# A 16-headed state-space stage whose decay exponents come from memory by broadcast transfers, and a first normalisation folded into the next stage

## The diff under test

The bf16 parts, the pick and identity loads and the two matmuls a unit are gone. The running sums go to memory once in float32; SyncE then loads four units at a time (128 x 4 x 384 float32, each row sent to all partitions) into a ring of three, GpSimd adds the mask in place, and ScalarE takes the exponential in place. The two freed banks of PSUM go to scores (3 to 4) and to work (2 to 3). GpSimd's small tail operations stand between its masks. The first block is gone: its layer norm is folded into the first one of rwkv through the scaled variance, and x is loaded there pair by pair.

```diff
@@ -85,6 +85,18 @@
+    def find_scaled(self, dve, row_of, scale, shift):
+
+        for r in range(self.rows):
+            dve.bn_stats(self.parts[:, r, :], row_of(r))
+        dve.drain()
+        for r in range(self.rows):
+            dve.bn_aggr(self.moments[:, r, :], self.parts[:, r, :])
+        dve.drain()
+        dve.tensor_scalar(self.shifted[:], self.moments[:, :, 1], scale, shift, ALU.mult,
+                          ALU.add).then_inc(self.moments_ready, 1)
+        dve.drain()
+
...
-def prologue(core, x_dram):
...
-    RING, SCORES = 4, 3
+    QUAD, RING, SCORES = 4, 3, 4
+    QUADS = ALL // QUAD
     HALF_HEADS = HEADS // 4
+    sums_of = nc.dram_tensor("ssm_sums_of", (PAIRS, CH, EACH, 2, SPAN), F32, kind="Internal").ap()
...
-        parts, starts = sb("parts", [96, COUPLES, 2, SPAN], BF16), sb("starts", [P, COUPLES, PT, ROWS])
-        decay, mixer = sb("decay", [P, RING, SPAN]), sb("mixer", [P, 2 * EACH, SPAN])
+        ones_dt, starts = sb("ones_dt", [P, SEQ]), sb("starts", [P, PT, P])
+        decay, mixer = sb("decay", [P, RING, QUAD, SPAN]), sb("mixer", [P, 2 * EACH, SPAN])
...
-        dbank, gbank, ybank, work = core.bank[0:2], core.bank[2:5], core.bank[5], core.bank[6:8]
-        loads = 12
+        gbank, ybank, work = core.bank[0:4], core.bank[4], core.bank[5:8]
+        loads = 9
...
-                      11: [(i + 1, "turn_x", 0)], 14: [(i - 1, "turn_fresh", 0)]}.get(slot, [])
+                      12: [(i + 1, "turn_x", 0)], 15: [(i - 1, "turn_fresh", 0)]}.get(slot, [])
...
+            sp.wait_ge(cum_ready, 1)
+            home = sums_of.rearrange("i c e j k -> (i c e) j k")
+            rows = cum.rearrange("h (j t) -> h j t", j=2)
+            sp.dma_start(home[:, :, 0:SEQ], rows).then_inc(cum_kept, 16)
+            sp.dma_start(home[:, :, SEQ:SPAN], rows[:, :, P:SEQ]).then_inc(cum_kept, 16)
+            sp.wait_ge(cum_kept, 32)
+            for k in range(QUADS):
+                i, c, j, e = place(k * QUAD)
+                if k >= RING:
+                    sp.wait_ge(mixer_done, (k - RING + 1) * QUAD)
+                sp.dma_start(decay[:, k % RING],
+                             sums_of[i, c, e:e + QUAD, j, :].partition_broadcast(P)).then_inc(sums_in[k % RING], 16)
...
+            def mask(k):
+
+                if k < QUADS:
+                    pool.wait_ge(sums_in[k % RING], 16 * (k // RING + 1))
+                    diagonal = decay[:, k % RING, :, 0:SEQ].rearrange("p r (b k) -> p r b k", k=P)
+                    pool.tensor_tensor(diagonal, diagonal,
+                                       future[:].unsqueeze(1).unsqueeze(1).broadcast_to([P, QUAD, 2, P]),
+                                       ALU.add).then_inc(masked, 1)
+
+            pool.wait_ge(weights_in, 16 * loads)
             bend_x(0)
-            for i in range(PAIRS + 1):
-                if i > 0:
-                    root(i - 1)
-                    tail.of_branch.power(pool, i - 1)
-                if i + 1 < PAIRS:
-                    bend_x(i + 1)
-                if i > 0:
-                    tail.of_x.power(pool, i - 1)
+            mask(0)
+            mask(1)
+            for i in range(PAIRS):
+                for kk in range(UNITS // QUAD):
+                    mask(i * UNITS // QUAD + kk + 2)
+                    if kk == 2 and i > 0:
+                        root(i - 1)
+                    elif kk == 4 and i > 0:
+                        tail.of_branch.power(pool, i - 1)
+                    elif kk == 5:
+                        if i + 1 < PAIRS:
+                            bend_x(i + 1)
+                        if i > 0:
+                            tail.of_x.power(pool, i - 1)
+            root(PAIRS - 1)
+            tail.of_branch.power(pool, PAIRS - 1)
+            tail.of_x.power(pool, PAIRS - 1)
...
-            def fade(n):
-
-                i, c, j, e = place(n)
-                bank = dbank[n % 2]
-                wait_from(pe, decay_done, n - 1)
-                pe.matmul(bank[:, 0:SPAN], pick[:, (i % 2) * HEADS + c * EACH + e, :], parts[:, i // 2, j, :], start=True,
-                          stop=False)
-                pe.matmul(thirds(bank[:, 0:SEQ]), ident16[:], future[:].unsqueeze(1).broadcast_to([P, 2, P]),
-                          start=False, stop=True).then_inc(decay_up, 1)
-
             def two_units(n):
 
-                fade(n)
-                fade(n + 1)
...
-            pe.wait_ge(parts_ready, 1)
-            for q in range(COUPLES):
-                for t in range(PT):
-                    last = pe.matmul(ybank[:, (q * PT + t) * ROWS:(q * PT + t + 1) * ROWS],
-                                     parts[:, q, t // 2, (t % 2) * P:(t % 2 + 1) * P], unpick[:], start=True, stop=True)
+            pe.wait_ge(cum_ready, 1)
+            for t in range(PT):
+                last = pe.transpose(ybank[:, t * P:(t + 1) * P], cum[:, t * P:(t + 1) * P], core.ident[:])
...
-                act.wait_ge(decay_up, n + 1)
-                wait_from(act, mixer_done, n - RING + 1)
-                row = (i % 2) * HEADS + c * EACH + e
-                act.activation(from_first(decay[:, n % RING, :]), from_first(dbank[n % 2][:, 0:SPAN]), ACT.Exp,
-                               bias=starts[:, i // 2, 2 * j, row:row + 1])
-                act.activation(from_second(decay[:, n % RING, :]), from_second(dbank[n % 2]), ACT.Exp,
-                               bias=starts[:, i // 2, 2 * j + 1, row:row + 1]).then_inc(decay_done, 1)
+                act.wait_ge(masked, n // QUAD + 1)
+                row = (i * CH + c) * EACH + e
+                own = decay[:, n // QUAD % RING, n % QUAD, :]
+                act.activation(from_first(own), from_first(own), ACT.Exp, bias=starts[:, 2 * j, row:row + 1])
+                act.activation(from_second(own), from_second(own), ACT.Exp,
+                               bias=starts[:, 2 * j + 1, row:row + 1]).then_inc(decay_done, 1)
...
-            flat16 = part16[:].rearrange("h j t -> h (j t)")
-            for part in range(3):
-                dve.tensor_copy(flat16, cum)
-                dve.drain()
-                for q in range(COUPLES):
-                    to, of = slice(32 * part, 32 * part + ROWS), slice(q * ROWS, (q + 1) * ROWS)
-                    dve.tensor_copy(parts[to, q, :, 0:SEQ], part16[of])
-                    dve.tensor_copy(parts[to, q, :, SEQ:SPAN], part16[of, :, P:SEQ])
-                if part < 2:
-                    dve.tensor_tensor(cum, cum, flat16, ALU.subtract)
-                dve.drain()
-            dve.sem_inc(parts_ready, 1)
+            dve.sem_inc(cum_ready, 1)
...
+                        if slot == 13 and has_tail:
+                            fresh(i - 1)
                     elif slot == 8 and has_tail:
                         take_out(i - 1)
                     elif slot == 10 and has_tail:
                         tail.dve_stream(dve, i - 1)
-                    elif slot == 11 and more:
+                    elif slot == 12 and more:
                         spread_x(i + 1, 0)
-                    elif slot == 12 and has_tail:
-                        fresh(i - 1)
...
+            def load_x(i):
+                sp.dma_start(core.normed[:, i * PT:(i + 1) * PT, :],
+                             x_dram[2 * i:2 * i + 2].rearrange("b (h p) c -> p (b h) c", p=P)).then_inc(x_in[min(i, 2)], 16)
+
+            load_x(0)
+            sp.dma_start(pre_rows[:].rearrange("p a c -> p (a c)"),
+                         dram["rwkv_pre_rows"].partition_broadcast(P)).then_inc(rows_in, 16)
+            sp.dma_start(core.ident[:], dram["identity"]).then_inc(ident_in, 16)
+            for to, what in ((cols, "cols"), (low, "low"), (wide, "wide"), (high, "high")):
+                sp.dma_start(to[:], dram[f"rwkv_{what}"]).then_inc(weights_in, 16)
+            load_x(1)
             sp.dma_start(heads[:], dram["rwkv_heads"]).then_inc(heads_in, 16)
-            for to, what in ((cols, "cols"), (wide, "wide"), (low, "low"), (high, "high")):
-                sp.dma_start(to[:], dram[f"rwkv_{what}"]).then_inc(weights_in, 16)
-            sp.dma_start(pre_rows[:].rearrange("p a c -> p (a c)"),
-                         dram["rwkv_pre_rows"].partition_broadcast(P)).then_inc(weights_in, 16)
+            for i in range(2, PAIRS):
+                load_x(i)
...
-                pre.power(pool, i)
+                pre.power_shifted(pool, i)
...
-                pre.find_moments(dve, lambda r: core.normed[:, i * PT + r, :])
+                if i < 2:
+                    dve.wait_ge(x_in[i], 16)
+                else:
+                    dve.wait_ge(x_in[2], 16 * (PAIRS - 2))
+                pre.find_scaled(dve, lambda r: core.normed[:, i * PT + r, :], 1.0 + EPS, EPS * EPS)
+                if i == 0:
+                    dve.wait_ge(rows_in, 16)
...
-        prologue(core, dram["x"])
-        core.end_of_block()
```

(55 more changed lines are left out.)

## The program it belongs to

```python
x = L0_attn_x                                        # (16, 256, 128)
x = x + _layernorm(_L0_attn_ref(_layernorm(x), ...)) # starts with a layer norm of its own input
...
x = x + _layernorm(_L2_attn_ref(_layernorm(x), ...)) # the 16-headed stage
...
def _L2_attn_ref(u, W_in, conv_w, conv_b, delta_param, W_gate, norm_w, W_out):   # 16 heads of 16, 64 states
    z = u @ W_in                                     # x (256), B and C (64 x 16 each), dt (16)
    x = silu(causal_conv(x, conv_w, conv_b))
    delta = softplus(dt + delta_param)
    a_bar = exp(-delta * abs(dt))
    h_t = a_bar_t * h_(t-1) + x_t B_t                # per head, over 256 steps
    y_t = h_t . C_t
    y = sigmoid(u @ W_gate) * y
    y = y * rsqrt(mean(y * y) + eps) * norm_w
    return y @ W_out
```

## Where the time went without the edit

| what | value |
|---|---|
| time, median of 3 | 4098.84 us (4097.56 to 4126.65) |
| profiled execution | 4102.86 us, span 4101.0 us |
| busy over the span | PE 3059.9, DVE 2253.3, ACT 2041.3, POOL 1259.9 us |
| mean granted TensorE clock | 0.869 |
| first block | to about 50 us |
| the 256 units of the 16-headed block | about 2470 to 2970 us |
| transfers, issue to landing | 768 KB: rwkv_kept 15.3 us, ssm_pick 7.4, mamba_pick 5.0, local_wqkv 4.6; 256 KB: 2.7 to 4.0 |

### Profiler output for the unedited kernel

One profiled execution on the slowest core, in us unless ns is written; L12 is line 12 of the kernel. 1 busy time (PEld: TensorE's weight loads), 2 busy tenths in 40 slices (PEclk: granted clock), 3 DMA queues, 4 the chain that ended last, 5 costly groups with the idle time before them and its releaser, 6 DMA issues. The chain is left out here.

```text
span 4101.0 us, 57444 instructions
## 1 busy us (share of the span) xinstructions
PE 3059.9 (75%) x16172; PEld 2052.1 (50%) x16173; DVE 2253.3 (55%) x6018; ACT 2041.3 (50%) x4823; POOL 1259.9 (31%) x1277
## 2 busy tenths in 40 slices
PE   2656995567954778886888859999929639677698
PEld 1214773345951555663656635555529514454576
DVE  4875884530235577664777844454521356686344
ACT  3445662422634178884888835555506425310132
POOL 1001221215132176662766610100033440155000
PEclk9878997877976699998999979999959869888799
DMA  1441002132831000000000000000047510000000
GB/s 31 69 76 28 11 5 72 41 101 71 239 102 37 22 1 1 0 0 22 1 1 0 1 23 1 1 1 1 1 129 221 155 28 1 2 0 0 22 0 20
DMA packets 143358, 158.04 MB, mean 39 GB/s; under 512 B 23681, under 2 KB 108914, under 8 KB 142578
## 3 DMA queue, kind: packets, MB, share of 16 engines
q1 hardware_dynamic: 128434, 132.52, 11.9%
q0 software_dynamic: 8192, 16.79, 1.3%
q10 hardware_dynamic: 6528, 6.29, 1.1%
HBM read 104.16 MB, written 39.87 MB: 35 GB/s over the span
## 5 line engine op out<-in xcount | busy, mean ns | idle before, releaser
L2934 POOL TENSOR_TENSOR local_size<-local_size,local_half_powers 128x8 f32<-128x8 f32 x128 | 256.3, 2002 | 198.5 <-DVE local_size L3000 194.5
L2638 PE MATMUL bank<-local_wqkv,local_shifted 128*128 128x512 f32 x384 | 207.6, 633 | 55.4 <-DVEq L2992 24.7
L886 ACT ACTIVATE moe_hid<-bank,moe_record 128x128 f32<-128x128 f32 x640 | 182.4, 369 | 83.2 <-PE bank L793 79.9
L1110 DVE TENSOR_TENSOR moe_outs<-bank,moe_record 128x128 f32<-128x128 f32 x160 | 46.3, 291 | 316.1 <-PE bank L806 286.4
L107 POOL TENSOR_TENSOR branch_norm_shifted<-branch_norm_moments,eps 128x4 f32<-128x4 f32 x48 | 9.5, 198 | 656.0 <-DVE branch_norm_moments L100 655.9
L1899 DVE TENSOR_TENSOR ssm_mixer<-ssm_decay,bank 128x384 f32<-128x384 f32 x256 | 131.4, 550 | 129.6 <-PE bank L1687 80.9
L926 POOL DMA_INDIRECT moe_found<-moe_sorted_outs,moe_slots x128 | 122.7, 959 | 223.9 <-DMA moe_sorted_outs<-moe_outs 152.6
L2822 ACT ACTIVATE local_probs<-bank,local_peak 128x128 f32<-128x128 f32 x512 | 181.7, 379 | 10.1 <-issue 8.3
L806 PE MATMUL bank<-moe_seconds,moe_hid 128*128 x1280 | 178.7, 284 | 7.9 <-issue 3.7
L793 PE MATMUL bank<-moe_rows_t,moe_record 128*128 128x128 f32 x1280 | 181.1, 287 | 0.0
L2926 POOL TENSOR_TENSOR local_turned_part<-local_raw,local_tables 128x512 f32<-128x512 f32 x128 | 165.6, 1294 | 28.7 <-ACT local_raw L2801 27.5
(11 more groups left out here) (608 smaller groups left out, 8649.5 us busy)
## 6 DMA issues: line engine op xcount, KB each, us to landing
moe_record<-in_moe_records_dram SPq DMA_DIRECT2D x160, 322.0 KB
moe_sorted_rows<-moe_found SPq DMA_DIRECT2D x20, 512.0 KB, 6.2
moe_rows_in<-moe_sorted_rows SPq DMA_DIRECT2D x80, 128.0 KB
moe_sorted_outs<-moe_outs SPq DMA_DIRECT2D x80, 128.0 KB
rwkv_kept<-rwkv_keep SPq DMA_DIRECT2D x8, 768.0 KB, 15.3
rwkv_gate<-rwkv_kept SPq DMA_DIRECT2D x8, 512.0 KB, 3.6
moe_seconds<-in_moe_records_dram SPq DMA_DIRECT2D x16, 256.0 KB, 4.0
rwkv_values<-rwkv_sent_v ACTq DMA_DIRECT2D x16, 128.0 KB
```

Source lines behind the costliest of these rows:

```text
L886: last = act.activation(hid[:, k % 2, f, :], hbank[k % 2][:, f * UNIT:(f + 1) * UNIT], ACT.Gelu_apprx_tanh, bias=record[:, k, B1 + f:B1 + ...
L2638: pe.matmul(bank[:], shifted[:, at, t * P:(t + 1) * P], wqkv[:, part * INNER:(part + 1) * INNER], start=True, stop=True).then_inc(a_up, 1)
L2934: pool.tensor_tensor(part, part, half_powers[:], ALU.pow).then_inc(scaled, 1)
```

## Expected

The prediction took TensorE to set the 16-headed stage's pace, just ahead of the new supply. From 4098.8 us it subtracted 53 (first block), 95 (stage) and 4 (start-up), giving 3947 us, range 3905 to 4005.

## Measured

Faster: a run takes 3.4% less time than it did.

The changed kernel takes 3971.16 us (median, 3959.41 to 3984.75) against 4110.8 us for the kernel before on the same chips: ratio 0.9657, 95% interval 0.9637 to 0.9677. The profiled executions have spans of 3962.0 and 4101.0 us, 139 us apart.

| mark | before, us | after, us | lead of after |
|---|---|---|---|
| first statistics of rwkv | 57.1 | 3.5 | 53.6 |
| slots of moe0 known | 911.3 | 857.5 | 53.8 |
| first routed product of moe0 | 1008.1 | 972.4 | 35.7 |
| weights of the 16-headed stage requested | 2426.5 | 2397.1 | 29.4 |
| first masked product | 2471.9 | 2434.8 | 37.1 |

A forecast was written before the change was run, and what follows sets the result against it.

The forecast's parts named there:

- 53 us for the folded first block: Start of rwkv: first statistics begin about 3.5 us in, not at 57.11, the block otherwise unchanged; about 53 us saved.
- 95 for the 16-headed stage: 16-headed stage: falls from 500 to about 405 us, including 15 us charged for GpSimd waits; saves 95 us.
- 4 for its start-up: Filling the stage's pipe: memory round trip added, splitting into bf16 parts and pick load saved; net 4 us saved.
- 83 us go: 16-headed stage: removed matmuls of two units occupy TensorE for 0.65 us, so 128 of them are 83 us.
- 28.6 us of waits for exponentials: 16-headed stage: TensorE's 28.6 us of waiting before the removed matmuls goes too.
- TensorE sets the pace: 16-headed stage: TensorE is busy 459.76 of 500 us, against 288.55 on ScalarE and 248.28 on VectorE.
- about 405 forecast: 16-headed stage: about 390 us if the supply keeps up, plus 15 us for GpSimd waits, gives about 405.
- a load of four units (a quad) at 5.5 us: New supply: a 768 KB load estimated at 5.5 us, from 2,048 KB that landed in 8.1 us.
- its mask at 2.5: GpSimd's mask: 1,024 elements a partition take 2.5 us, from 1265 ns for 512.
- the ring of three such buffers at 5.5 us a quad: New supply: load, mask and 3 us exponential lead over two quad times give 5.5 us, just under TensorE's 6.1.
- The fear of 15.3 us a load: Strongest slower case: loads take 15.3 us, a quad 10.4, the stage 666, kernel near 4208; slower by over 1%: 0.04.
- The 15 us that I charged for GpSimd's order: 16-headed stage: gating product and tail's powers stand behind a mask that waits for its load; 15 us of waits.

## Review

### Why the prediction was right in its total and incomplete in its cause

The change made the kernel 139.6 us faster (4110.8 to 3971.2, ratio 0.9657). The forecast was 3947 us with 3905 to 4005 as its range, from three terms: 53 us for the folded first block, 95 for the 16-headed stage, 4 for its start-up.

**The main cause.** The stage fell from 499.2 to 401.3 us because two things came together: TensorE lost two matmuls a unit, and the two PSUM banks that they had used became a fourth bank for scores and a third one for projections ("work"). Taking the matmuls away with three score banks gave 12.5 of the 97.9 us; with the fourth score bank in place their removal was worth 49.5 us. In the table, "blank" are matmuls of zeros with as many columns as the removed ones (384 and 256 a unit), put back where nothing waits for them. The stage's length, first to last masked product:

| | matmuls on TensorE | no matmuls |
|---|---|---|
| 3 score banks, 2 work banks | 499.2 us (the kernel before) | not run |
| 3 score banks, 3 work banks | 490.5 us (blank) | 486.7 us |
| 4 score banks, 2 work banks | 465.2 us (blank) | 415.7 us |
| 4 score banks, 3 work banks | not run, no bank left for them | 401.3 us (the changed kernel) |

Down the left column and then to the right, the 97.9 us are 8.7 for the new supply and a third work bank, 25.3 for the fourth score bank (with one work bank less), 49.5 for the matmuls and 14.4 for the third work bank. In another order the parts are other ones, since they depend on each other.

**The step that failed.** The forecast said: two units of the removed matmuls hold TensorE for 0.65 us, so 83 us go, with 28.6 us of waits for exponentials, since TensorE sets the pace. With three score banks that step is false: without such matmuls the stage took 486.7 us, and adding blank ones cost 3.8 us. The error was to take a TensorE that was busy 92% of the stage as proof that its work was the limit. Its queue of scores was a limit right behind: TensorE writes the scores of two units at a time, three banks let the second of them wait for a product that VectorE has yet to make, and everything behind it in TensorE's program waits too (58 waits, 59.4 us, against 9 and 32.2 with four banks). At the same time the granted clock stood at 0.89 and not 0.94, and a pair of projections took 2.08 us where it fell to the lower level, against 1.12. Waiting, a slower clock and scores that overlap less took the place of the removed work. The diff gave scores a fourth bank in one line, and the forecast gave that line no term.

The 28.6 us of waits were a second miss. They went, but TensorE's idle time in the stage only fell from 40 to 33 us, since its waits for the masked product rose from 6.6 to 32.2. Seven of the nine that are left, one for each pair of sequences but the last, are 3.6 to 4.7 us long, and the one below begins at ScalarE: it loads the table of another function and back (1.28 us each) for the gate, computes the gate and the bend, and meanwhile makes no exponentials, so VectorE has no product to make and TensorE no free bank. From the changed kernel:

```profile
2514.70 1.28 ACT L1736 ACT_TABLE_LOAD   x1
...
2516.00 0.60 ACT L1736 ACTIVATE ssm_gate<-bank 128x512 f32<-128x512 f32 x1
2516.49 1.14 ACT L1741 ACTIVATE ssm_bend<-ssm_conv 128x512 f32<-128x512 f32 x2
...
2517.65 1.28 ACT L1762 ACT_TABLE_LOAD   x1
...
2518.94 0.51 ACT L1762 ACTIVATE ssm_decay<-ssm_decay,ssm_starts 128x256 f32<-128x256 f32 x1
...
2519.91 1.11 DVE L1873 TENSOR_TENSOR ssm_mixer<-ssm_decay,bank 128x384 f32<-128x384 f32 x2 [0.16 <-ACT ssm_decay L1763]
...
2520.52 2.20 PE L1664 MATMUL bank<-ssm_c_rows,ssm_b_rows 64*128 64x256 f32 x8 [3.70 <-DVE ssm_mixer L1873]
```

With four score banks TensorE's work does count, at a smaller size: blank matmuls put back cost 49.5 us, not 83. That the stage still came out as forecast (401.3 us measured, about 405 forecast) is luck: what the matmuls and the waits did not give, the banks gave, and they stood in no term.

**The supply.** The forecast priced a load of four units (a quad) at 5.5 us, its mask at 2.5 and the ring of three such buffers at 5.5 us a quad, just under TensorE's 6.1. Measured were 4.9 us a load and 2.17 us a mask. With the mask cut to 8 elements the stage took 400.8 us, so the mask does not bind, and ScalarE waited for a mask only 6.9 us in the whole stage of the changed kernel. The fear of 15.3 us a load, which would have ended near 4208 us, did not come true: the 768 KB store keeps its 15.0 us in the changed kernel, the broadcast loads of the same size take a third. The 15 us that I charged for GpSimd's order were not isolated.

**The first block.** The forecast took everything behind the fold as unchanged. Its 53 us were won in full at the start (57.1 to 3.5 us) and kept until moe0, the first block with routed experts (53.8 us), where 18 were lost. With the first block alone folded the kernel gained 34 us, and lost 21 at the same place. Beside GpSimd's 64 scatters, TensorE's unrolled code for the own expert runs whole for a while and then comes mostly in single matmuls, with gaps of about 1.7 us in which it waits for nothing that the profile shows. The gaps start 46 us after the first scatter in the kernel before, 29 us after it with the fold, and end about 6 us after the last scatter has started. This would fit a TensorE that runs out of fetched instructions while the scatters hold the transfer engines, and whose position in the fetched stream moved when the first block's code went. The Trainium skill says, in Runtime: NRT & Kernel Launch, Instruction fetch mechanics, that each engine's instruction memory is refilled in blocks of 16 KiB by a DMA queue of its own while it executes. The traces show the gaps and when they start; they do not show the refill. Moving the code by itself, or holding the scatters back, was not tried, so this cause is argued and not shown.

**The sum.** Of the 152 us forecast 139.6 came. By the two profiles the fold was worth 29.4 us at the start of the 16-headed stage and not 53 (18 lost in moe0, 6 after it), the stage's start-up 7.7 and not 4, the stage 97.9 and not 95, and 3.7 came behind it. The other 12 of the 24 us between 3947 and 3971 lie in the starting point: the forecast started from a median of 4098.8 us, and the kernel before took 4110.8 in the runs that it is compared with.

### What to carry to other kernels

When a change frees a resource (a bank, a buffer) together with work, give each its own term, and test the two apart: here the matmuls were worth 3.8 us with three score banks and 49.5 with four. An engine that is busy 92% of a stage can still be held by the depth of a queue; look for a two-step instruction group whose second half waits for a consumer, and count how often. A busy share can itself hide stops: compare the mean time of one instruction with the busy time of its group. In a long program compare the lead at several marks behind a gain; here 18 of 53 us were given back where unrolled code ran beside many small transfers.

### What the runs showed of the hardware that I had not expected

- With matmuls taken away, TensorE's clock can fall. With three score banks the granted clock was 0.96 with the blank matmuls and 0.89 without them; in the kernel with four banks, without them, it was 0.94. What TensorE did before each fall was not compared in detail.
- GpSimd's masks slow VectorE's instructions that read two tensors from SBUF: the convolution's products took 972 ns against 746 with small masks. The masked product, which reads one of its tensors from PSUM, kept its 550 ns. The Trainium skill says the same in GPSIMD Engine Reference, Specifications: the SBUF interfaces are shared with VectorE, with contention for instructions in a 2-port perf mode or with two SBUF inputs. The traces agree for the second kind. One group that reads a single tensor from SBUF slowed too, the scaling of the branch (L128, 128x128), 473 ns against 341 with small masks; in which mode it runs the traces do not show.
- ScalarE's exponential of 256 columns takes 498 ns out of SBUF, against 477 ns out of PSUM before.
- Loads that send 6 KB of memory to all 128 partitions, 768 KB in all, land in 4.9 us in the median of 64, at 121 GB/s of mean traffic over the stage. The store of 768 KB in rwkv takes 15.0 us in the same kernel.
